# The features' stage as one straight pipeline, and the ternary weights made in the cross attention

## The chip, the cores and the metric

The kernel runs on one core of a Trainium2 chip. The metric is the device time of one execution in microseconds (us). The engines are PE (matrix products and transposes), DVE (vector), ACT (activations), POOL (GpSimd) and SP, which here only issues DMAs and waits; DVE, ACT and POOL work on tiles of 128 partitions.

## What is computed

A decoder layer on x (2 batches x 2048 tokens x 512, f32) with a context of 2 x 77 tokens:

```python
# 1. tree attention: 16 heads, 5 sigmoids a token and head; causal
paths = sigmoid(x @ Wp + bp)
sim = cumprod(pq * pk + (1 - pq) * (1 - pk), -1).sum(-1) / 5
x = layernorm(x + (softmax(sim) @ (x @ Wv)) @ Wo)
# 2. cross attention over the 77 rows of the context
q, k, v = x @ Wq + bq, ctx @ Wk + bk, ctx @ Wv2 + bv
x = layernorm(x + softmax(mask(q @ k.T / sqrt(32))) @ v @ Wo2 + bo)
# 3. feed-forward; w_gate, w_up: 2048 x 512, w_down: 512 x 2048
def bitlinear(x, w):
    s = 1 / mean(abs(w))                      # ternary weights
    wq = clip(round(w * s), -1, 1) / s
    sx = 127 / max(abs(x), -1)                # rows of x to 8 bits
    return (clip(round(x * sx), -128, 127) / sx) @ wq.T
x = layernorm(x + bitlinear(silu(bitlinear(x, w_gate)) * bitlinear(x, w_up), w_down))
```

## The kernel before

Four stages follow each other, with a barrier of all engines between blocks. Every engine's row of instructions is written by hand and runs in order; semaphores tie them together.

*Keys and values of the context* (`cross_keys_values`, lines 172 to 246): PE turns ctx, then makes `xkeyT` and `xvalue`. SP issues its loads and, behind them, the first loads of the next stage (`load_next`).

*Features' stage* (`features_and_values`): x is taken in 8 chunks of 512 rows, the two batches in turn, with a loop over pairs. A chunk has 4 tiles of 128 rows. For each tile PE turns x (line 390), ACT keeps it (478), PE projects it on Wv and Wp (400), ACT and DVE evict values and logits (485, 597, 598). For each chunk ACT takes tanh (516), DVE builds 32 products, scales them to features and splits these in two f16 parts (610 to 620), PE turns the parts (444), ACT evicts them to `featT` (523). SP stores values and features to DRAM, `v_d` and `feat_d` (361, 365). `featT` has one buffer, and a chunk's stores must have landed before `stored` is raised.

Between these, `schedule` places the three weight matrices of the feed-forward, one in each pass of the loop. POOL loads a matrix in four tiles `natural` (547), DVE sums magnitudes (569), PE adds them over the partitions (436), DVE makes mean and scale (577 to 580), ACT rounds (490), DVE clamps to -1..1 in bf16 (587, 588), PE turns 64 blocks (414), and ACT evicts them to `ternaryT` (497).

*Tree attention* (`tree_attention`): 8 items of 4 heads. At its start SP loads the four chunks of item 0 from `feat_d` and `v_d` (`load`, lines 765 to 769), each with seven DMAs, then the weights of the next stage.

*Cross attention* (`cross_attention`): 8 units of 512 rows, as a list of jobs, the `course`. Every engine walks over the same list and does its part of each job, so the list sets the order everywhere. `start()` opens it, `phase(u)` is one steady unit, in which units u - 1, u and u + 1 overlap, and `close(u)` ends it. The jobs of a unit: `load`, `scale` (993), `cap` (the mask, 1386 and 1387), `out` (1189, evicted at 1339), `norm1`, `turn` (1219), `bias` (POOL, 1295), `query` (1223), then for each of 4 tiles `scores` (PE 1229; DVE 1368, 1372, 1373), `exp` (ACT 1255), `invert` (DVE 1379, 1380; POOL 1301), `softT` (PE 1233, ACT 1267), `weigh` (1238), `out2` (1189), then `norm2` and `store`. Jobs of narrow results take turns in three PSUM banks; `scores` and `softT` share the other four.

*Feed-forward* (`feed_forward`): 32 tiles against `ternaryT`.

## Time and profile before

| | us |
|---|---|
| median of 3 runs | 1695.65 (1695.14 to 1700.3) |
| the profiled execution | 1697.47 |
| its span | 1695.6 |

| stage | starts at | ends at |
|---|---|---|
| constants, keys and values of the context | 0 | 25 |
| features' stage | 25 | 250 |
| tree attention | 250 | 830 |
| cross attention | 831 | 1339 |
| feed-forward | 1340 | 1695 |

| busy in the span | PE | DVE | ACT | POOL |
|---|---|---|---|---|
| us | 1570.9 | 1369.3 | 965.3 | 301.0 |
| share | 93% | 81% | 57% | 18% |

A stage ends when all engines have left it, so the engine that is busy nearly all the time in a stage sets its length, and idle time of another engine costs nothing unless that engine waits for it. A timeline gives the start of each run of equal instructions, its length, its engine and line, and in brackets how long the engine had been idle and what ended that.

### The profile page before, as it was taken

The numbers are of one execution on the slowest core, as the hardware profiler recorded it, in microseconds if no ns is written. First come the engines' busy times: TensorE is split into PE (matmuls) and PEld (weight loads), VectorE is DVE, ScalarE is ACT, GpSimd is POOL, SyncE is SP. The second block draws the span as 40 slices with busy tenths as digits, with TensorE's granted clock in tenths as the row PEclk, the third lists the DMA queues.
The fourth block names the chain that finished last, engine by engine and source line by source line (L and its number), as shares of the span: only waits on it lengthen the run. The fifth ranks groups of instructions, "written<-read, shape, count | busy, mean of one in ns | idle before, by whom it ended". The sixth has DMA issues, their size and how long they took to land. (4 is left out here: it accounts for less than half of the span.)

```text
span 1695.6 us, 39222 instructions
## 1 busy us (share of the span) xinstructions
PE 1570.9 (93%) x16225; PEld 846.9 (50%) x16254; DVE 1369.3 (81%) x1556; ACT 965.3 (57%) x1102; POOL 301.0 (18%) x324
## 2 busy tenths in 40 slices
PE   7988848999999999999879999999999699999997
PEld 5766634444444444444345555555555344444443
DVE  2877628999999999999648778777877599999995
ACT  1465628999999999999323233323323255544442
POOL 3113000000000000000022132223222124444434
PEclk9999969999999999999889999999998899999999
DMA  7457455426334254441122302331200244544543
GB/s 247 141 179 220 124 140 155 108 54 134 81 88 108 54 134 120 99 108 54 37 80 79 104 36 69 103 89 41 79 26 1 84 100 113 112 117 112 116 110 80
DMA packets 213372, 171.00 MB, mean 101 GB/s; under 512 B 100044, under 2 KB 173772, under 8 KB 213222
## 3 DMA queue, kind: packets, MB, share of 16 engines
q1 hardware_dynamic: 209381, 156.23, 35.9%
q0 software_dynamic: 3840, 12.59, 2.5%
q8 instruction: 117, 1.92, 0.5%
q14 instruction: 34, 0.27, 0.1%
HBM read 105.33 MB, written 42.47 MB: 87 GB/s over the span
## 5 line engine op out<-in xcount | busy, mean ns | idle before, releaser
L893 ACT ACTIVATE probs<-psum 128x1024 f32<-128x1024 f32 (+1 forms) x576 | 524.5, 1001 | 51.6 <-PE psum L823 25.0
L935 DVE TENSOR_TENSOR sums<-sums,probs 128x2048 f32<-128x2048 f32 (+2 forms) x224 | 414.5, 1851 | 20.4 <-ACT probs L893 1.3
L823 PE MATMUL psum<-queryT,keyT 128*32 128x512 f16 (+3 forms) x5120 | 334.5, 349 | 15.9 <-DMA value<-v_d 15.4
L839 PE MATMUL psum<-probs,value 128*32 128x512 f32 (+3 forms) x2560 | 296.6, 530 | 15.2 <-ACT numer L898 13.9
L823 PEld LDWEIGHTS psum<-queryT,keyT 128*32 128x32 f16 x5120 | 155.6, 97 | 212.7 <-issue 112.7
L1529 PE MATMUL psum<-ternaryT,xqT 128*128 128x512 bf16 x1011 | 226.0, 380 | 16.2 <-DMA xqT<-xq 12.7
L1560 ACT ACTIVATE hid<-psum,undo 128x512 f32<-128x512 f32 x128 | 87.4, 684 | 156.6 <-PE psum L1529 156.6
L1529 PEld LDWEIGHTS psum<-ternaryT,xqT 128*128 128x128 bf16 x1024 | 100.3, 98 | 138.2 <-DMA xqT<-xq 13.2
L1287 POOL TENSOR_TENSOR rstd<-moments,eps 128x4 f32<-128x4 f32 x16 | 3.2, 199 | 811.5 <-DVE moments L1345 811.5
L400 PE MATMUL psum<-w_vz,xT 128*128 128x296 f32 x512 | 135.7, 419 | 5.5 <-ACT xT L478 5.4
L1189 PE MATMUL psum<-xw_o,cT 128*128 128x512 f32 x256 | 121.9, 620 | 0.7 <-ACT cT L1269 0.7
L1537 PE MATMUL psum<-ternaryT,hqT 128*128 128x512 bf16 x496 | 116.6, 383 | 5.1 <-DMA hqT<-hq 4.3
L1189 PE MATMUL psum<-xw_o,tree_ctxT 128*128 128x512 f32 x256 | 118.6, 615 | 2.3 <-PEq L670 2.3
L1301 POOL TENSOR_TENSOR soft<-soft,inv 128x1232 f32<-128x1232 f32 x32 | 72.7, 2272 | 242.4 <-DVE inv L1380 242.4
L935 DVE TENSOR_TENSOR sums<-probs 128x2048 f32<-128x2048 f32 (+1 forms) x48 | 105.6, 2200 | 12.3 <-ACT probs L893 12.3
L1223 PE MATMUL psum<-resT,xw_q 128*128 128x512 f32 x256 | 113.2, 595 | 0.7 <-ACT resT L1262 0.7
L400 PEld LDWEIGHTS psum<-w_vz,xT 128*128 128x128 f32 x512 | 95.8, 192 | 34.8 <-ACT xT L478 7.4
L839 PEld LDWEIGHTS psum<-probs,value 128*32 128x32 f32 x2560 | 77.4, 110 | 61.8 <-ACT probs L893 24.7
L1654 DVE SCALAR_TENSOR_TENSOR hid<-psum,undo,hid 128x512 f32<-128x512 f32 x128 | 95.4, 746 | 15.3 <-PE psum L1529 12.0
L1267 ACT ACTIVATE softT<-psum 77x2048 f32<-77x2048 f32 x32 | 59.8, 1868 | 83.0 <-PE psum L1233 82.9
L827 PE MATMUL psum<-identity,causal 128*32 128x128 f16 x2048 | 103.3, 220 | 2.4 <-issue 2.4
L1255 ACT ACTIVATE soft<-soft 128x1232 f32<-128x1232 f32 x32 | 39.3, 1229 | 98.4 <-DVE soft L1373 98.4
(117 smaller groups left out, 2030.3 us busy)
## 6 DMA issues: line engine op xcount, KB each, us to landing
keyT<-feat_d SPq DMA_DIRECT2D x128, 128.0 KB, 3.0
queryT<-feat_d SPq DMA_DIRECT2D x64, 256.0 KB, 4.7
xs<-in_x SPq DMA_DIRECT2D x8, 1024.0 KB, 6.1
v_d<-vs SPq DMA_DIRECT2D x32, 256.0 KB, 6.2
feat_d<-featT SPq DMA_DIRECT2D x8, 1024.0 KB, 4.4
value<-v_d SPq DMA_DIRECT2D x32, 256.0 KB, 5.9
ctxT_d<-numer SPq DMA_DIRECT2D x32, 256.0 KB
tree_ctxT<-ctxT_d SPq DMA_DIRECT2D x8, 1024.0 KB, 5.5
```

Of the source, the lines that this page charges most:

```text
L400: last = nc.tensor.matmul(bank[VZ[t % 2][half]][:, 0:HALF], xT[b][:, t, d, :], w_vz[:, d, half * HALF:(half + 1) * HALF], start=(d == 0), ...
L823: last = nc.tensor.matmul(to[k:k + 32, bank, at:at + CH - q0], keyT[:, kt // NT, h, keys:keys + 32], queryT[:, qc, h, q0:CH], start=True, ...
L827: last = nc.tensor.matmul(to[k:k + 32, bank, at:at + P], core.causal[:, k:k + 32], core.identity16[:], start=False, stop=True)
L839: last = nc.tensor.matmul(psum[32 * h:32 * h + 32, NUM, q0:CH], value[:, kt // NT, kt % NT, 32 * h:32 * h + 32], probs[n % RING][:, h, q0:CH],
L893: nc.scalar.activation(into, heads, ACT.Exp, scale=1.0 / DEPTH).then_inc(exped.sem, 1)
L935: nc.vector.tensor_tensor(into[:, :, q0:CH], other[:, :, q0:CH], tile[:, :, q0:CH], ALU.add)\
L1189: last = nc.tensor.matmul(out, of[:, d, t * P:(t + 1) * P], w[:, d, :], start=(d == 0), stop=(d == ND - 1))
L1223: last = nc.tensor.matmul(bank(k), wq[:, d, t * P:(t + 1) * P], xT[:, d, :], start=(d == 0), stop=(d == ND - 1))
L1529: last = nc.tensor.matmul(psum[:, banks[c % len(banks)], :], xqT[n % 2][:, d, :], w[:, d, c * CH:(c + 1) * CH], start=(d == 0), stop=(d == ...
L1537: last = nc.tensor.matmul(psum[:, DOWN[n % 2], :], hqT[n % 2][:, c, :], downT[:, c, :], start=(c == 0), stop=(c == NI - 1))
L1560: nc.scalar.activation(hid[n % 2][:, c * CH:(c + 1) * CH], psum[:, GATE[c % 2], :], ACT.Silu, scale=undo[n % U][:, 0:1]).then_inc(silu_don ...
L1654: nc.vector.scalar_tensor_tensor(out=part, in0=psum[:, UP[c], :], scalar=undo[n % U][:, 1:2], in1=part, op0=ALU.mult, op1=ALU.mult).then_i ...
```

## The change

1. **Features' stage.** The loop over pairs is gone: 8 chunks stand in a straight row, batch 0's four first. SP issues the first loads in the block of the constants, x's first tile ahead of the weights. PE's row is: turn tile g + 1, project tile g, and in each chunk's tiles 2 and 3 two tiles each of the feature transposes of the chunk before. `featT` and `vs` have two buffers, each with a semaphore of its own. DVE's features of chunk k stand behind the eviction of the next chunk's first tile.
2. **Keys and values of the context** are made at the end of this stage, from weights loaded into `xw["o"]` and `xw["q"]`; ACT, not DVE, evicts the keys, one activation for 128 partitions.
3. **Item 0's loads** of the tree attention (`load_item`) stand in the features' stage, chunk c behind the value stores of chunk 4 + c. The tree attention's SP begins with waits for the last two chunks' stores.
4. **The ternary weights** are made in the cross attention. A matrix is taken in 8 parts of 128 x 1024 and fetched twice by SP, once to be summed and once to be rounded, into two buffers. The jobs `sum`, `total`, `round` and `ternary` are placed at 51 marks, in each of which stands one group, and each group ends with the fetch for the group but one behind it. `ternary` ends in a DMA transpose to `ternaryT`, issued by SP. PE has only `total`.
5. **Order in the cross attention.** `bias` follows `turn` sooner, `load` stands before `norm1` of the unit ahead, `scale` follows `query` 2, `unpack` stands before `norm1`.

```diff
-        constants(nc, core)
-        features_and_values(nc, core, x, Wp, bp, Wv, (ctx, Wk, bk, Wv2, bv), (w_gate, w_up, w_down))
+            core.vs = [early_sb(f"vs{n}", [P, NT, D]) for n in range(2)]
+            core.featT = [early_sb(f"featT{n}", [P, H // 2, CH], F16) for n in range(2)]
+            features_and_values(nc, core, x, Wp, bp, Wv, ctx, Wk, bk, Wv2, bv)
+            tree_attention(nc, core, Wo, Wq, bq, Wo2, bo)
...
+        def first_loads(sp):
+            for t in range(NT):
+                sp.dma_start(xs[0][:, t], rows_of(0)[:, t]).then_inc(tile_loaded[t], 16)
+                if t == 0:
+                    sp.dma_start(w_vz[:, :, 0:D], Wv.rearrange("(d p) n -> p d n", p=P)).then_inc(w_loaded, 16)
+                    sp.dma_start(w_vz[:, :, D:D + NZ], Wp.rearrange("(d p) n -> p d n", p=P)).then_inc(w_loaded, 16)
+            sp.dma_start(bp_all[:], bp.rearrange("(a n) -> a n", a=1).broadcast_to([P, NZ])).then_inc(w_loaded, 16)
...
+            load_x(1)
+            load_kv()
+            for k in range(CHUNKS):
+                if k + 2 < CHUNKS:
+                    sp.wait_ge(x_turned, NT * (k + 1))
+                    load_x(k + 2)
+                if k:
+                    store_features(k - 1)
+                store_v(k)
+                if k >= PER_BATCH:
+                    c = k - PER_BATCH
+                    stored_chunks(core, sp, c)
+                    load_item(core, sp, 0, c)
+            store_features(CHUNKS - 1)
...
+            for g in range(TILES):
+                k, t = divmod(g, NT)
+                if g + 1 < TILES:
+                    turn(g + 1)
+                project(g)
+                if k and t == 2:
+                    turn_features(k - 1, (0, 1))
+                elif k and t == 3:
+                    turn_features(k - 1, (2, 3))
+            context_keys()
+            context_values()
+            turn_features(CHUNKS - 1, range(NT))
...
+            for k in range(CHUNKS):
+                own = Chain(dve, dve_chain, LINKS, k)
+                for t in range(1, NT):
+                    keep_vz(k * NT + t)
+                products(k, own)
+                if k + 1 < CHUNKS:
+                    keep_vz((k + 1) * NT)
+                features(k, own)
...
-            for c in range(QC):
-                load(0, c)
-
+            for k in range(B * QC - 2, B * QC):
+                stored_chunks(core, sp, k)
...
+            fetches = [("fetch", n, s, again) for n in range(len(weights)) for again in range(2) for s in range(PARTS)]
+            for r, (_, n, s, again) in enumerate(fetches):
+                if again:
+                    yield READY, [("round", n, s)]
+                    yield WEIGHTS, [("ternary", n, s)] + fetches[r + 2:r + 3]
+                else:
+                    yield READY, []
+                    yield WEIGHTS, [("sum", n, s)] + fetches[r + 2:r + 3]
+                if (s, again) == (PARTS - 1, 0):
+                    yield READY, []
+                    yield WEIGHTS, [("total", n)]
...
+            jobs = [("scores", u, 0), READY, ("exp", u, 0), WEIGHTS, ("out2", u - 1, 1), ("softT", u - 1, 3),
+                    ("invert", u, 0), READY, ("out2", u - 1, 2), ("weigh", u - 1, 3), ("scores", u, 1),
+                    ("out2", u - 1, 3), WEIGHTS, ("norm2", u - 1), ("store", u - 1), ("exp", u, 1), READY,
+                    ("invert", u, 1), WEIGHTS, ("out", u + 1, 0), ("out", u + 1, 1), ("softT", u, 0),
+                    ("out", u + 1, 2), ("weigh", u, 0), ("out", u + 1, 3), READY, WEIGHTS, ("load", u + 2),
+                    ("norm1", u + 1), ("softT", u, 1), READY, ("out2", u, 0), ("scores", u, 2), ("weigh", u, 1),
+                    ("turn", u + 1, 0), ("turn", u + 1, 1), WEIGHTS, ("turn", u + 1, 2), ("turn", u + 1, 3),
+                    ("exp", u, 2), ("bias", u + 1), READY, ("invert", u, 2), ("scores", u, 3), WEIGHTS,
+                    ("exp", u, 3), ("query", u + 1, 0), READY, WEIGHTS, ("query", u + 1, 1), ("query", u + 1, 2),
+                    ("scale", u + 2), ("invert", u, 3), ("softT", u, 2), ("query", u + 1, 3), ("weigh", u, 2),
+                    ("cap", u + 2)]
...
+                elif kind == "ternary":
+                    n, s = job[1:]
+                    ternary_made.wait(sp, k, job)
+                    first = s * BLOCKS * P
+                    sp.dma_start_transpose(core.ternaryT[:, n, first:first + BLOCKS * P].rearrange(
+                        "p (c r) -> p c r", r=P), ternary[s % 2][:]).then_inc(ternary_turned[s % 2].sem, 16)
```

Three places show what moves. First PE's row at the end of the features' stage and the first scores, before:

```order
L400 MATMUL psum<-w_vz,xT 128x296 x8
L444 MATMUL psum<-identity,parts 128x128 x16
L400 MATMUL psum<-w_vz,xT 128x296 x8
L444 MATMUL psum<-identity,parts 128x128 x48
L265 UNCONDITIONAL_BRANCH
L805 UNCONDITIONAL_BRANCH
L823 MATMUL psum<-queryT,keyT 32x512 x4
```

and now:

```order
L321 MATMUL psum<-w_vz,xT 128x296 x8
L332 MATMUL psum<-identity,parts 128x128 x16
L342 MATMUL psum<-identity,ctx_rows 128x77 x8
L352 MATMUL psum<-ctx_turned,xw_o 128x154 x16
L362 MATMUL psum<-xw_q,ctx_turned 77x512 x8
L332 MATMUL psum<-identity,parts 128x128 x32
L206 UNCONDITIONAL_BRANCH
L679 UNCONDITIONAL_BRANCH
L697 MATMUL psum<-queryT,keyT 32x512 x4
```

The context's products (342 to 362) stand between the last projection and the last chunk's feature transposes.

Second, SP's row in a chunk of batch 1 in the changed kernel; before, the seven loads of an item's chunk stood behind the barrier only:

```order
L261 DMA xs<-in_x 128x4x512
L283 DMA feat_d<-featT 128x8x512
L276 DMA v_d<-vs 128x4x128 x4
L509 DMA keyT<-feat_d 32x4x512 x4
L512 DMA queryT<-feat_d 64x4x512 x2
L513 DMA value<-v_d 128x4x128
```

The loads for item 0 (509 to 513) stand behind the chunk's value stores and ahead of the next load of x.

Third, DVE's row in a steady phase of the cross attention, from the scores of a unit's last tile to the mask's cap, before:

```order
L1368 TENSOR_TENSOR soft<-psum,cap 128x1232
L1372 TENSOR_REDUCE top<-soft 128x16
L1373 TENSOR_TENSOR soft<-soft,top 128x1232
L993 TENSOR_TENSOR tree_ctxT<-tree_ctxT,tree_inverse 128x2048
L1379 TENSOR_REDUCE total<-soft 128x16
L1380 RECIPROCAL inv<-total 128x16
L1386 TENSOR_SCALAR cap<-mask_in 128x308
L1387 TENSOR_SCALAR cap<-cap 128x308
```

and now:

```order
L1366 TENSOR_TENSOR soft<-psum,cap 128x1232
L1370 TENSOR_REDUCE top<-soft 128x16
L1371 TENSOR_TENSOR soft<-soft,top 128x1232
L1322 TENSOR_SCALAR ternary<-natural 128x1024
L1323 TENSOR_SCALAR ternary<-ternary 128x1024
L1322 TENSOR_SCALAR ternary<-natural 128x1024
L1323 TENSOR_SCALAR ternary<-ternary 128x1024
L867 TENSOR_TENSOR tree_ctxT<-tree_ctxT,tree_inverse 128x2048
L1377 TENSOR_REDUCE total<-soft 128x16
L1378 RECIPROCAL inv<-total 128x16
L1384 TENSOR_SCALAR cap<-mask_in 128x308
L1385 TENSOR_SCALAR cap<-cap 128x308
```

Two groups of the weights (1322, 1323) stand ahead of the scaling and of the sum for the division.

## Rows read from the trace of the kernel before

**Rows 1.** busy time in stretches: start:end, length, us and count by engine, PE clock, DMA

```profile
0.00:25.00 25.00, 14.02 (x56) 9.01 (x56) 10.69 (x38) 0.00 (x0) 1.34 (x12) 1.00 0.70 241
25.00:225.00 200.00, 175.42 (x1062) 135.98 (x1062) 130.51 (x180) 106.42 (x137) 38.75 (x48) 0.98 0.55 165
...
900.00:1260.00 360.00, 359.41 (x2658) 205.00 (x2660) 281.61 (x386) 117.71 (x124) 96.63 (x54) 1.00 0.25 71
1260.00:1345.00 85.00, 68.27 (x560) 39.75 (x555) 56.22 (x73) 26.09 (x25) 20.71 (x13) 0.88 0.10 33
```

**Rows 2.** timeline of the start: start, us, engine, line, operation [idle before]

```profile
6.61 1.29 PE L210 MATMUL psum<-identity,ctx_rows 77*128 77x77 f32 x8 [6.61 <-DMA ctx_rows<-in_ctx]
...
8.34 2.21 SPq L285 DMA_DIRECT2D bp_all<-in_L_attn_bp  x1
...
27.04 5.95 PE L400 MATMUL psum<-w_vz,xT 128*128 128x296 f32 x16 [0.43 <-ACT xT L478]
```

**Rows 3.** loads by name, KB each, median us from issue to landing

```profile
natural<-in_L_ffn_w_gate POOLq DMA_DIRECT2D x16, 256.0 KB, 5.4
...
bp_all<-in_L_attn_bp SPq DMA_DIRECT2D x1, 40.0 KB, 9.6
```

**Rows 4.** timeline of PE in the features' stage

```profile
51.53 0.60 PE L390 MATMUL psum<-identity,xs 128*128 128x128 f32 x4
...
60.49 1.06 PE L444 MATMUL psum<-identity,parts 128*128 128x128 f16 x16
61.39 4.21 PE L400 MATMUL psum<-w_vz,xT 128*128 128x296 f32 x16
```

**Rows 5.** timeline from the features' stage to the tree attention

```profile
235.31 0.37 SPq L365 DMA_DIRECT2D feat_d<-featT  x1
240.37 1.78 SPq L765 DMA_DIRECT2D keyT<-feat_d  x4
...
249.61 0.62 PE L823 MATMUL psum<-queryT,keyT 128*32 128x512 f16 x4 [15.38 <-DMA value<-v_d]
```

**Rows 6.** groups by line, count, busy, mean ns, idle before, of the engines ACT and PE

```profile
L1189 PE MATMUL psum<-xw_o,tree_ctxT 128*128 128x512 f32 x256 | 118.6, 615 | 2.3 <-PEq L670 2.3
...
L523 ACT ACTIVATE featT<-psum 128x1024 f16<-128x1024 f16 x32 | 30.6, 1019 | 8.7 <-PE psum L444 8.5
...
L223 PE MATMUL psum<-wv,ctx_turned 128*77 128x512 f32 x16 | 7.0, 592 | 0.0
...
L217 PE MATMUL psum<-ctx_turned,wk 128*128 128x154 f32 x32 | 5.9, 355 | 3.0 <-DMA bk_col<-in_L_xattn_bk 3.0
```

**Rows 7.** the same view, the weights' work on DVE

```profile
L569 DVE TENSOR_REDUCE row_sums<-natural 128x1 f32<-128x2048 f32 x12 | 27.1, 2276 | 0.0
...
L587 DVE TENSOR_SCALAR ternary<-natural 128x2048 bf16<-128x2048 f32 x12 | 14.9, 1245 | 0.0
...
L588 DVE TENSOR_SCALAR ternary<-ternary 128x2048 bf16<-128x2048 bf16 x12 | 8.6, 716 | 0.4
```

**Rows 8.** timeline of DVE in the cross attention, one place in two successive phases

```profile
977.04 1.44 DVE L1379 TENSOR_REDUCE total<-soft 128x16 f32<-128x1232 f32 x1 [1.22 <-ACT soft L1255]
...
1036.31 1.44 DVE L1379 TENSOR_REDUCE total<-soft 128x16 f32<-128x1232 f32 x1 [1.22 <-ACT soft L1255]
```

**Rows 9.** waits in the cross attention: who for whom, us in total, times, longest

```profile
DVE res L1357 <- POOL rstd L1290: 22.2, 15, 1.6
DVE total L1379 <- ACT soft L1255: 20.9, 16, 1.4
```

**Rows 10.** POOL and DVE at one moment, and the source line's min/median/max ns

```profile
978.85 2.38 POOL L1301 TENSOR_TENSOR soft<-soft,inv 128x1232 f32<-128x1232 f32 x1 [7.45 <-DVE inv L1380]
...
979.15 2.25 DVE L1387 TENSOR_SCALAR cap<-cap 128x308 f32<-128x308 f32 x1
...
L1387 DVE TENSOR_SCALAR cap<-cap x8: 320/2247/2247, 837.6 to 1216.2; 128x308 f32<-128x308 f32 x8
```

**Rows 11.** timeline of PE in the close of the cross attention

```profile
1282.51 5.89 PE L1189 MATMUL psum<-xw_o,cT 128*128 128x512 f32 x8
```

More of the change, by code:

```diff
@@ L364, in store @@
                 dst = core.feat_d[b * H:(b + 1) * H].rearrange("(g a) s f (i t) -> i (a s f) g t", a=2, t=CH)
[L365 to L374 removed]
+                sp.dma_start(dst[i], featT[k % 2][:]).then_inc(core.f_stored[k % 2], FS)
@@ L536, in _ @@
[L536 to L549 removed]
+                                         ACT.Copy).then_inc(f_kept, 1)
@@ L1057, in cross_attention @@
         rstd = [sb(f"rstd{n}", [P, NT]) for n in range(2)]
+        natural = [sb(f"natural{n}", [P, BLOCKS * P]) for n in range(2)]
+        ternary = [sb(f"ternary{n}", [P, BLOCKS * P], BF16) for n in range(2)]
+        row_sums = sb("row_sums", [P, PARTS])
+        mean, scale = sb("mean", [P, 1]), sb("scale", [P, 1])
         psum = core.psum
-        WIDE, ROUND_ROBIN = ("scores", "softT"), ("out", "out2", "turn", "query")
-        BY_DVE, BY_ACT = ("out", "out2", "scores"), ("turn", "query", "softT", "weigh")
@@ new lines, in with_weights @@
+        def with_weights(course):
+            groups, out = weight_jobs(), []
+            for job in course:
+                if job in (READY, WEIGHTS):
+                    place, jobs = next(groups)
+                    assert place == job
+                    out += jobs
+                else:
+                    out.append(job)
+            assert next(groups, None) is None
+            return out
+        def start():
+            return [("scale", 0), ("load", 0), ("cap", 0), ("out", 0, 0), ("out", 0, 1), ("out", 0, 2),
+                    ("out", 0, 3), ("unpack",), ("fetch", 0, 0, 0), ("fetch", 0, 1, 0), ("load", 1), ("norm1", 0),
+                    ("turn", 0, 0), ("turn", 0, 1), ("turn", 0, 2), ("turn", 0, 3), ("bias", 0), ("query", 0, 0),
+                    READY, ("query", 0, 1), WEIGHTS, ("scale", 1), READY, ("query", 0, 2), WEIGHTS, READY,
+                    ("query", 0, 3), ("cap", 1), WEIGHTS]
@@ L1106, in cross_attention, with fetch_loads @@
         assert B == 2 and NT == 4 and QUADS == 4
-        course = start() + [job for u in range(UNITS - 2) for job in phase(u)] + close(UNITS - 1)
+        course = with_weights(start() + [job for u in range(UNITS - 2) for job in phase(u)] + close(UNITS - 1))
+        def fetch_loads(job):
+            return max(1, BLOCKS * P // weights[job[1]].shape[0])
         def kinds(*names, by=1):
@@ L1180, in _ @@
                 take(k, job)
+            for turned in ternary_turned:
+                sp.wait_ge(turned.sem, 16 * PARTS // 2 * len(weights))
         @block.tensor
@@ L1305, in _ @@
                 take(k, job)
-        LINKS = {"out": 3, "out2": 3, "norm1": NT - 1, "norm2": NT - 1, "scores": 1, "invert": 1, "cap": 1, "scale": 0, "unpack": 0}
+        LINKS = {"out": 3, "out2": 3, "norm1": NT - 1, "norm2": NT - 1, "scores": 1, "invert": 1, "cap": 1, "scale": 0, "unpack": 0, "sum": 0,
+                 "total": 2, "ternary": 1}
         def links(job):
```

676 lines of the change are left out of this document (293 added, 383 removed).

## The prediction

> **What bounds the kernel now.** I read the stretches first: what each engine did in each stage, and whether PE left time. In the features' stage PE is busy for 175.4 of 200 us, in the cross attention for 359.4 of 360 us, DVE for 281.6 of those 360, at a granted clock of 1.00 there [rows 1]. So PE bounds both stages that the change touches, and the reader is to see two kinds of time: work that PE does beside its projections, and holes. The features' stage begins late, since its first projection starts at 27.04 us, behind the block of the context's keys and values [rows 2]. It ends with a hole: the last features are issued to DRAM at 235.31, the first load of keys goes out at 240.37 and PE's first scores start at 249.61 [rows 5]. Between, two tiles take 8.96 us of PE (51.53 to 60.49), so 4.48 each, and the features' transposes of two tiles 0.90 (60.49 to 61.39) [rows 4].
>
> **The start.** The change issues x's first tile, the two weights, three more tiles and bp at once, beside the making of the constants. Before, ten loads stand ahead, bp's load is issued at 8.34 and takes 9.6 us to land [rows 2, 3]. What PE must have is now 1 + 1 + 0.2 MB; the first 25 us moved 241 GB/s [rows 1], which makes 9.3 us, and the first bytes need some time before that: PE's first use of any load comes at 6.61 today, behind constants that the new loads don't wait for [rows 2], so it is less than that; I take 2.7, an estimate, and let the first projection start at 12 us. Bounds: 9 (a rate above the mean) and 16 (bp, the last of them, issued by 6.5, of which its own issue takes 2.2, and landing as slowly as its 9.6). The first tile's products alone took 5.95 us [rows 2], 6.2 with what is turned among them, instead of 4.48; I let that stay.
>
> **The tiles.** 192 ternary transposes and their evictions leave the stage, and with them DVE's 12 sums and 12 pairs. What is left for PE: 31 tiles of 4.48 = 138.9, and 13 pairs of features' transposes of 0.90 = 11.7. DVE was busy for 130.5 us in the stretch of 200 [rows 1], of which 27.1 + 14.9 + 8.6 were the weights' [rows 7]; 80 are left, 10 for a chunk of 19.7. ACT has four evictions of featT of 1.0 a chunk [rows 6], and 106.4 of 200 us in all with the weights' work in it. Neither can take the place of PE, and the order puts a chunk's feature transposes three tiles (some 14 us) behind its last projection, which covers DVE's 10 and the wait for one eviction between them. I put nothing more here; a wait of 0.9 us a chunk, as PE's room allows, would make +6. The last projection then ends at 12 + 6.2 + 138.9 + 11.7 = 168.8 us. DMA moves 3 MB a chunk, from the fifth chunk on 4.3 MB with the first item's loads: 4.3 MB in 19.7 us is 218 GB/s, under the 241 of rows 1. These loads sit in SP's queue behind the v stores that wait for the end of the chunk; the next x load behind them has more than a chunk of lead.
>
> **The tail.** PE used to end the stage on DVE's last features, and then on the loads. Now the context's keys and values fill it: two feature transposes 0.9, turning and evicting the context until 4 us, keys 4 to 6 (5.9 of busy in rows 6, of which part was at low clock), values 7.0, then four evictions of featT of 1.0 and 0.5 ahead of them. That is 20 us, and the change of blocks costs 2.3, as it does for PE at the next border [rows 6]. Scores then start at 168.8 + 22.3 = 191.1, as all of the first item's loads but the last chunk's have landed and those of the last are needed late. Before they started at 249.61: **58.5 us are gained**. Bounds: 50 (start at 16, +6 of waits in the tiles) and 64 (start at 9, keys at full clock, no loss at the border). The tree attention itself is untouched, and I cost it at nothing: nothing in it is moved, and the stores and weight loads of SP follow as they did.
>
> **The cross attention takes the weights.** PE gets three tiny products and nothing else; the turning is done by 24 DMA transposes from SP. DVE gets 24 sums of half the old shape, 2.276/2 plus a little of fixed time, 1.2 each, and 24 pairs, (1.245 + 0.716)/2 plus the same, 1.1 each [rows 7]; ACT 24 roundings of 1.0, of which it works 20 in 60 today (117.7 of 360) [rows 1]. There are 7 groups in each of six phases, 3 in the start, 6 in the close. A phase lasts 59.27 us (977.04 to 1036.31) [rows 8]; the stretch holds 6.07 of them, so DVE idles for (360 - 281.6)/6.07 = 12.9 us in each. The seven groups add 7 x 1.17 = 8.2. Most stand where DVE waits today: behind scores, while ACT takes the exponentials (20.9 us of waits in all), and ahead of a normalisation, while POOL takes the root (22.2 in all) [rows 9]. Over 8 units that is 5.4 us a phase, and four groups fill 4.8 of it. Three groups, 3.4 us, are left, and one more cost: DVE's single-source operations can be held by POOL. The cap's second pass takes 320 ns when POOL is idle and 2247 in most phases, ending with POOL's multiplication [rows 10]. One ternary pair behind an "invert" and one beside the moved bias would wait some 2 us, in half of the phases' groups: +2 a phase. So 5.4 us must go into the other 7.5 us of idle. Bounds for PE: 0 a phase (it fits) and 5.4 (none does). I take 1.2, near the lower end, as 7.5 is more than 5.4, but above it, since PE's bank for the next scores is freed only shortly before it is wanted. Six phases make 7, the close with six groups 2, where PE idles already; the start 0, since DVE waits there for PE. **9 us are given back**, bounds 0 and 39. The natural loads now stand in SP's queue, each two jobs ahead, and behind them stand the unit's loads and stores; with 8.5 us between groups I cost that at nothing, and if that cover is gone it is rival (d).
>
> The Trainium skill (page "SBUF — State Buffer", section "Who interferes with whom") says that a tensor_scalar in a mode with two ports and a GpSimd operation lock each other out for a whole instruction, and that tensor_reduce never takes part. The trace agrees for the cap (2247 against 320 ns). By that rule the 24 sums are free of POOL and the 24 pairs are not, which leaves the sum as it is; were the sums held too, the two extra microseconds of a phase would be four, and the bound 39 would be 51.
>
> **Sum.** The profiled execution took 1697.5 us, 1.8 above the median of the runs. 1697.5 - 58.5 + 9 = 1648.0; less 1.8 that is **1646 us**.
>
> **Rivals.** (a) *The weights hide wholly*: groups fit the gaps, 0 given back, or the start is at the lower bound: 1637. For it, the 12.9 us of idle; against it, PE never idles, so there is no slack in its row. (b) *PE's waits cost clock*: in the close, where PE has waits, the granted clock is 0.88 on the mean [rows 1], and eight products of 512 columns took 5.89 us, where the mean of the group is 118.6/256 x 8 = 3.7 [rows 6, 11]. If each phase got such a stretch of three groups, 6 us on top of 1.2, the phases give back 43 and the time is 1680. If it happens in two or three phases, 1661. (c) *The features' stage keeps a wait*: DMA at 218 GB/s delays loads or x, the gain is 45: 1660. (d) *Slower than before*: the natural loads come late. Sums and roundings wait in the rows of DVE and ACT for a load that is issued only two jobs ahead, behind SP's waits and 24 transposes. From 49.5/51 = 1.0 us of PE's wait a group on nothing is gained; at 1.3 us it is 1646 - 9 + 66 = 1703. Against it, a quarter of a weight's old load landed in 5.4 us [rows 3] where 8.5 are to be had; only groups that stand close together, as the two in the third row of the order, could be late. (e) *The start or the tail does not move*, as a load or the border of a block holds PE: first scores at 215, 1670; nothing in the rows speaks for it.
>
> **How the numbers follow.** Forecast 0.52 (its own 1638 to 1655); (a) 0.18; (b) 0.10, (c) 0.10, (d) 0.04, (e) 0.06. The range 1632 to 1668 leaves out the strong form of (b), (d), most of (e), and holds the bounds 50 and 64 of the gain with small give-backs. A difference of 0.3%, 5 us, is about what a measurement can tell from none: faster 0.95, same 0.01, slower 0.04.
>
> **What would show it.** First projection near 12 us, first scores near 191, tiles of 4.4 to 4.5 us without gaps. In the cross attention: DVE over 90% busy, its waits on ACT and POOL for exponentials and roots nearly gone, phases of 60 to 61 us, PE clock at 1.00. Wrong would be: pauses of PE over 2 us a phase, scores that start after 200, or waits of DVE on the natural loads.

## The result, and the profile after

| | before | after |
|---|---|---|
| median, us | 1696.49 (1695.14 to 1700.3, 4 runs) | 1669.51 (1668.78 to 1675.43, 4 runs) |
| ratio to before | 1 | 0.9845, 95% interval 0.9817 to 0.9873 |
| profiled execution | 1697.47 | 1675.43 |
| first scores of the tree attention | 249.61 | 187.09 |
| tree attention, from there to the first product of the cross attention | 581.4 | 579.1 |
| cross attention, from there to the first product of the feed-forward | 514.9 | 557.7 |

The kernel became 27 us faster, where 50 were forecast, and the time lies 1.5 us outside the range. The first half came as told; the cross attention gave back 42.8 us in the profiled execution. That one was 5.9 us above its median; the ladder of runs below makes it 37 by the medians. A part of the miss was made good by luck: the first half gained 62.5 us where 58.5 were forecast, and the tree attention was 2.3 us shorter, for which I have no cause (in the runs below its end lies 3 us apart from one execution to another).

Busy time in stretches, of the changed kernel (columns as in [rows 1]):

```profile
0.00:25.00 25.00, 15.10 (x58) 11.53 (x59) 1.46 (x11) 4.50 (x7) 1.33 (x12) 1.00 0.78 249
25.00:187.00 162.00, 156.27 (x895) 121.14 (x894) 85.41 (x126) 64.27 (x108) 0.00 (x0) 1.00 0.58 169
830.00:1190.00 360.00, 332.40 (x2332) 187.53 (x2331) 316.36 (x402) 123.18 (x129) 92.53 (x49) 0.95 0.54 135
```

PE works 156.3 of 162 us in the features' stage at clock 1.00, where it was 175.4 of 200 [rows 1]. In the cross attention it fell from 359.4 of 360 to 332.4, at clock 0.95 (the stretch begins 16 us before the first phase; in 846 to 1206 it is 338.5, at 0.96). DVE went from 281.6 to 316.4, 88%, not over 90 as the forecast asked; PE, which was full, has the holes. DMA went from 71 to 135 GB/s.

PE's timeline at the start, which answers [rows 2, 4]:

```profile
10.98 1.11 PE L310 MATMUL psum<-identity,xs 128*128 128x128 f32 x4 [4.70 <-DMA bp_all<-in_L_attn_bp]
11.89 6.00 PE L321 MATMUL psum<-w_vz,xT 128*128 128x296 f32 x16
...
18.16 4.15 PE L321 MATMUL psum<-w_vz,xT 128*128 128x296 f32 x16
...
22.15 0.60 PE L310 MATMUL psum<-identity,xs 128*128 128x128 f32 x4
22.59 4.15 PE L321 MATMUL psum<-w_vz,xT 128*128 128x296 f32 x16
```

The first projection starts at 11.89, the first tile takes 6.27 us (to 18.16) and every other 4.43 us (18.16 to 22.59). The end of the stage, which answers [rows 5, 6]:

```profile
164.74 1.66 PE L321 MATMUL psum<-w_vz,xT 128*128 128x296 f32 x6
...
170.08 4.44 PE L352 MATMUL psum<-ctx_turned,xw_o 128*128 128x154 f32 x32 [2.25 <-ACT ctx_turned L414]
174.35 7.03 PE L362 MATMUL psum<-xw_q,ctx_turned 128*77 128x512 f32 x16
...
187.09 0.62 PE L697 MATMUL psum<-queryT,keyT 128*32 128x512 f16 x4 [2.61 <-ACTq L42]
```

The last projection ends at 166.4, the context's products fill the time in which DVE makes the last features, and scores start 20.7 us later. The wait of 15.38 us for a load has gone.

In the cross attention, PE at the borders of its parts. L1185 with x24 are the first three queries of a unit; they stand once a phase:

```profile
766.15 15.87 PE L1145 MATMUL psum<-xw_o,tree_ctxT 128*128 128x512 f32 x32 [2.28 <-PEq L558]
...
845.40 0.60 PE L1156 MATMUL psum<-row_sums,ones 128*128 128x8 f32 x2 [6.12 <-DVE row_sums L1301]
845.85 13.54 PE L1185 MATMUL psum<-resT,xw_q 128*128 128x512 f32 x24
...
1242.41 11.55 PE L1185 MATMUL psum<-resT,xw_q 128*128 128x512 f32 x24
...
1323.89 6.34 PE L1527 MATMUL psum<-ternaryT,xqT 128*128 128x512 bf16 x23 [13.05 <-DMA xqT<-xq]
```

From 766.15 to 845.85, the start, are 79.7 us (before 74.3, from 831.00 to 905.33); the six phases to 1242.41 take 396.6, 66.1 each, where one took 59.27 [rows 8]; from there to the feed-forward at 1323.9 are 81.5 (before some 85). The loss is in the phases, 41 us, and in the start, where the pause of 6.12 us at the first `total` stands. The third `total` has such a pause too: at 1176.43, in the phases, PE waits 5.54 us for a query's bank that DVE's work on the `total` still holds (`PE psum L1185 <- DVE dequant` below).

Two places in one phase show how a pause comes about. First POOL, DVE and ACT:

```profile
1036.62 4.52 POOL L1263 TENSOR_TENSOR res<-res,bo_all 128x2048 f32<-128x2048 f32 x1 [5.45 <-PE psum L1181]
...
1038.08 4.35 DVE L1371 TENSOR_TENSOR soft<-soft,top 128x1232 f32<-128x1232 f32 x1
...
1042.46 1.23 ACT L1217 ACTIVATE soft<-soft 128x1232 f32<-128x1232 f32 x1 [5.24 <-DVE soft L1371]
```

The bias is POOL's addition of two SBUF tiles, and DVE's subtraction at line 1371 also reads two. It begins while POOL is at work, ends 1.3 us after POOL (1041.14) and takes 4.35 us. Of the 32 subtractions seven run beside the addition in this way. Each of the seven ends 1.29 to 1.30 us after it, and together they take 34.1 us, where seven others take 10.1. The source line shows the spread:

```profile
L1371 DVE TENSOR_TENSOR soft<-soft,top x32: 1441/1442/5502, 810.6 to 1286.0; 128x1232 f32<-128x1232 f32 x32
```

Then SP, ACT and PE, some 5 us on:

```profile
1043.65 6.22 SPq L1119 DMA_TRANSPOSE ternaryT<-ternary  x1
...
1049.92 0.58 SPq L1112 DMA_DIRECT2D natural<-in_L_ffn_w_up  x1
...
1051.09 3.40 SPq L1119 DMA_TRANSPOSE ternaryT<-ternary  x1
...
1051.86 3.67 PE L1185 MATMUL psum<-resT,xw_q 128*128 128x512 f32 x8 [1.76 <-ACT qT L1233]
...
1054.54 0.58 SPq L1112 DMA_DIRECT2D natural<-in_L_ffn_w_up  x1
1056.43 1.15 ACT L1223 ACTIVATE natural<-natural,scale 128x1024 f32<-128x1024 f32 x1 [4.72 <-DMA natural<-in_L_ffn_w_up]
...
1060.54 1.94 PE L1200 MATMUL psum<-softT,xvalue 77*32 77x128 f32 x32 [5.01 <-ACT softT L1235]
...
1062.41 2.01 PE L1191 MATMUL psum<-xkeyT,qT 32*128 32x77 f32 x32
```

PE's wait of 1.76 us comes from the late subtraction: the exponentials and the query's eviction stand behind it. The other has another cause. The transpose behind the unit's loads takes 6.22 us to issue, the fetch behind it is issued at 1049.92 and lands at 1056.43, ACT waits for it for 4.72 us, and behind this rounding in ACT's row stand the evictions of queries and softT. PE waits 5.01 us for softT, and then 32 products of 77 columns that take 1.13 us at full clock take 2.01 (granted clock 0.50, its lower level, from 1060.5 to 1064.5). The waits of the stage, which answer [rows 9]:

```profile
DVE ternary L1322 <- ACT natural L1223: 14.8, 4, 6.6
...
DVE res L1355 <- POOL rstd L1258: 9.6, 12, 1.5
...
PE psum L1185 <- DVE dequant L1311: 5.5, 1, 5.5
...
ACT natural L1223 <- DMA natural<-in_L_ffn_w_up: 4.7, 1, 4.7
...
DVE total L1377 <- ACT soft L1217: 2.0, 2, 1.4
```

The waits for roots and exponentials fell from 43.1 to 11.6, as was foretold. The groups by line, which answer [rows 7]:

```profile
L1371 DVE TENSOR_TENSOR soft<-soft,top 128x1232 f32<-128x1232 f32 x32 | 70.1, 2192 | 1.1
...
L1301 DVE TENSOR_REDUCE row_sums<-natural 128x1 f32<-128x1024 f32 x24 | 29.1, 1219 | 3.2 <-DMA natural<-in_L_ffn_w_gate 2.5
...
L1322 DVE TENSOR_SCALAR ternary<-natural 128x1024 bf16<-128x1024 f32 x24 | 16.7, 694 | 15.5 <-ACT natural L1223 14.8
...
L1323 DVE TENSOR_SCALAR ternary<-ternary 128x1024 bf16<-128x1024 bf16 x24 | 16.0, 668 | 0.8
```

The weights' own work was well priced: a sum 1.22 us (1.2 was taken), a pair 1.36 (1.1 was taken). The first operation of the pair always took its 0.69 us; the second ran 5.8 us over its minimum of 426 ns in all. The subtraction was not priced at all: 70.1 us in 32, where it was 50.5 before.

### The profile page after: what moved, and what is told of

The parts are those of the page before. It is cut to its first block and busy times, and to the rows that moved or that the text cites. A ratio compares the mean times of both kernels' runs of the same rounds, so it can differ in the third digit from the quotient of the medians.

```text
span 1673.6 us, 38485 instructions
## 1 busy us (share of the span) xinstructions
PE 1559.4 (93%) x16033; PEld 836.0 (50%) x16062; DVE 1390.8 (83%) x1557; ACT 948.2 (57%) x1100; POOL 266.9 (16%) x276
## 5 line engine op out<-in xcount | busy, mean ns | idle before, releaser
L1185 PE MATMUL psum<-resT,xw_q 128*128 128x512 f32 x256 | 122.3, 634 | 13.7 <-ACT qT L1233 7.5
```

Of the source, the lines that this page charges most:

```text
L1185: last = nc.tensor.matmul(bank(k), wq[:, d, t * P:(t + 1) * P], xT[:, d, :], start=(d == 0), stop=(d == ND - 1))
```

## The experiments

All ratios are to the kernel before on the same chips, whose median lay between 1696.6 and 1698.1 us; a thousandth is 1.7 us. The question: what are the 37 us? T1: fetches late in SP's row. T2: the moved bias. T3: the weights' work on DVE itself. The diffs show the lines that matter; a run that leaves out the fetches also fills their buffers with a constant and fixes the mean. The intervals make a difference between two runs uncertain by some 4 to 6 us (an estimate, from the root of the sum of the squares of their half widths).

**One, the bias back.**

```diff
-                    ("exp", u, 2), ("bias", u + 1), READY, ("invert", u, 2), ("scores", u, 3), WEIGHTS,
+                    ("exp", u, 2), READY, ("invert", u, 2), ("scores", u, 3), WEIGHTS,
...
-                    ("cap", u + 2)]
+                    ("cap", u + 2), ("bias", u + 1)]
```

> One job moves: POOL's `bias` of a steady phase goes back from its place behind exp(u, 2) to the end of the phase, behind `cap`, where it stood before the change; the weights' groups stay. The changed kernel has a median of 1669.5 us. Theory T1 (the natural fetches stand late in SP's row, ACT and DVE wait for them, and what is queued behind them on ACT is late for PE): nothing moves, 1666 to 1673. Theory T2 (the moved bias holds DVE's subtraction at line 1371, 4.35 us instead of 1.44, once or twice a phase): line 1371 returns from a mean of 2.19 us to 1.6, DVE has 18 us more in six phases, and PE's pauses behind DVE go, 1655 to 1664.

Measured: 0.9803 (0.9787 to 0.9820), 1665.5 us. Line 1371 has a mean of 1.71 us: in four phases a subtraction still runs beside the addition, for 2.7 us. PE's pauses behind qT are gone, and those at the first and third `total` fell from 6.12 and 5.54 to 2.98 and 1.48 us. But behind softT there are now four pauses where there were two. T2 holds for a part, 7 us, a little less than it had promised. What is left, in ACT's row and PE's (the fetch was issued at 1037.65, behind a unit's loads and a transpose, and took 8.0 us to land):

```profile
1045.64 1.15 ACT L1223 ACTIVATE natural<-natural,scale 128x1024 f32<-128x1024 f32 x1 [3.45 <-DMA natural<-in_L_ffn_w_up]
...
1049.75 1.08 PE L1200 MATMUL psum<-softT,xvalue 77*32 77x128 f32 x32 [2.83 <-ACT softT L1235]
```

**Two, the fetch ahead of the transpose.**

```diff
-                    yield WEIGHTS, [("ternary", n, s)] + fetches[r + 2:r + 3]
+                    yield WEIGHTS, [("ternary", n, s)] + fetches[r + 2:r + 3] + [("send", n, s)]
```

SP issues the transpose at `send`, no longer at `ternary`.

> In SP's row only: behind each `ternary` the next natural fetch is issued first and the DMA transpose of the finished part behind it (it was the other way round); all else as in the changed kernel, 1669.5 us. T1 (the transposes, of which the first behind a unit's loads took 6.22 us to issue, make the fetches late): ACT's wait of 4.7 us at 1056 and DVE's of 6.55 us go down by 3 to 6 us each, and the time by 5 to 12, to 1658 to 1664. T2 (bias): no change, 1666 to 1673. T3 (it is the weights' work on DVE itself, some 8 us a phase, that has no room): no change either.

Measured: 0.9830 (0.9806 to 0.9855). The pause behind softT at 1060 is gone, those behind qT stay (1.7 to 2.0 us in four phases). The interval overlaps with the changed kernel's, so T1 in this form is not borne out: 2.5 us, not told from nothing.

**Three and four, without fetches, and without the weights.**

```diff
                 elif kind == "fetch":
+                    return
```

> Leaves out the fetches of the three weights: the two natural buffers hold a constant written once by POOL, and the mean is set to a constant, so the output of the feed-forward is not the layer's. Sums, totals, roundings, ternary pairs and the 24 DMA transposes stay where they are. T1 (the fetches' lateness is the main cost): no wait of ACT or DVE on natural is left, PE's pauses behind qT and softT go and its clock stays at 1.00, 1645 to 1655. T2 and T3 (DVE's held and added work): at most 5 us less than the 1669.5 of the changed kernel, 1664 to 1670.

```diff
-                    yield WEIGHTS, [("sum", n, s)] + fetches[r + 2:r + 3]
+                    yield WEIGHTS, []
...
-                    yield WEIGHTS, [("total", n)]
+                    yield WEIGHTS, []
```

> Leaves out nearly all of the weights' work in the cross attention: no fetch, sum, total, ternary pair or transpose. At the place of each of the 24 roundings ACT writes one part of ternaryT from another weight, about as long and without a wait, so the output of the feed-forward is not the layer's. The order of all other jobs is that of the changed kernel. It gives the full price of the weights in this order of jobs. By the reading of the two traces (cross attention 42.8 us longer in the profiled runs, 36 by the medians) it is 1633, range 1628 to 1640. By the prediction's term (9 us given back) it would be 1660, and the rest would lie in the new order of jobs, which stays here.

Measured: 0.9795 (0.9779 to 0.9811) without fetches, 1663.7 us, at the edge of what T2 and T3 told; with the bias moved, the fetches are worth 8 us. Without the weights 0.9698 (0.9682 to 0.9714), 1647.2 us: 14 us above the 1633 that I expected. So there is a loss that is not the weights'. PE's timeline without them:

```profile
855.21 5.37 PE L1183 MATMUL psum<-resT,xw_q 128*128 128x512 f32 x8 [2.06 <-ACT qT L1230]
...
980.24 3.67 PE L1183 MATMUL psum<-resT,xw_q 128*128 128x512 f32 x8 [2.05 <-ACT qT L1230]
```

The same pause of 2.05 us in each of the six phases, behind ACT's qT, in two of them with low clock behind it (5.37 us for products that take 3.67). It was hidden in the trace of the changed kernel among the others.

**Five to eight: pairs of edits.** Five is one and two together:

> Both earlier edits at once: `bias` at the end of the phase, and each natural fetch issued ahead of the DMA transpose. Alone they gave 0.9803 and 0.9830 of the kernel before (the changed kernel 0.9845). Theory A (two causes that each hold the same PE pauses up: either one alone leaves the pause to the other): together more than the sum of 0.0042 and 0.0015, ratio 0.970 to 0.976, 1647 to 1657 us; PE's pauses behind qT and behind softT both gone. Theory B (the effects are separate and add up): ratio 0.9788, 1662 us. Theory C (the rest is DVE's own added work): 0.980, as with the bias alone.

Measured: 0.9787 (0.9766 to 0.9808), 1661.2 us. Theory A is out: its range ends at 0.976, below the interval, and together the edits give no more than apart. B (0.9788) and C (0.980, as with the bias alone) both lie in the interval, so this run does not tell whether the earlier fetch is worth anything. Six is four with the bias back:

> Leaves out the weights' work as before (24 ACT operations of the same length fill ternaryT, so the feed-forward's output is not the layer's), and puts `bias` back to the end of the phase. Without the weights' work the changed order took 1647.2 us, with a pause of PE of 2.05 us at the queries of each phase, behind ACT's qT. If the moved bias makes that pause (it holds DVE's subtraction for the last tile, so exp, and the eviction behind it on ACT, come late): all six pauses go, 6 x 2.05 = 12.3, 1633 to 1637 us, and the cross attention is as long as before the change. If it is exp(u, 3), now ahead of the first query's eviction, that makes the pause: no change, 1647.

Measured: 0.9627 (0.9606 to 0.9649), 1632.8 us, as the first case has it. The line of the subtraction by groups, first with the moved bias, then with the bias back, both without weights:

```profile
L1370 DVE TENSOR_TENSOR soft<-soft,top 128x1232 f32<-128x1232 f32 x32 | 70.7, 2210 | 1.1
```

```profile
L1370 DVE TENSOR_TENSOR soft<-soft,top 128x1232 f32<-128x1232 f32 x32 | 49.8, 1557 | 1.1
```

20.9 us of DVE, 3.5 in each of six phases, and with it PE's six pauses. The stage is then as full as before the change:

```profile
830.00:1190.00 360.00, 360.00 (x2620) 204.25 (x2620) 279.08 (x386) 137.80 (x144) 97.90 (x56) 1.00 0.26 74
```

So without the weights the moved bias costs 12 us (0.0071), with them 7; that the weights' pauses cover the rest is my reading and not shown. The chain: POOL's bias holds the subtraction of tile 2, so scores and exp of tile 3 are late, and behind exp(u, 3) on ACT now stands the first query's eviction, for whose bank PE's last query waits. The other changes of the order cost nothing: a phase takes 59.27 us as before, and from the first product of the cross attention to the feed-forward there are 508.3 us, 6.6 fewer than before.

Seven is three with the bias back:

> Leaves out the fetches (the natural buffers hold a constant, the mean is a constant, so the feed-forward's output is not the layer's) and has `bias` at the end of the phase; sums, roundings, ternary pairs, totals and transposes stay. Against the run with the bias back alone (0.9803) it gives the price of late fetches once the bias no longer hides it. If the fetches make PE's pauses behind softT (2.9, 1.6, 2.8, 1.8 us with low clock behind them): 0.971 to 0.974, 1650 to 1654 us. If DVE's added work makes them: 0.979 to 0.981.

Measured: 0.9741 (0.9716 to 0.9767), the first case: 10 us for the fetches. Eight moves the first `total` one job on:

```diff
+            out.remove(("total", 0))
+            out.insert(out.index(("query", 1, 0)) + 1, ("total", 0))
```

> As the kernel with both edits, and in addition the first matrix's `total` stands one job later, behind query(1, 0). Before that PE waits there for DVE's last sum (6.12 us in the changed kernel, 2.98 with the bias back), since the sum stands in DVE's row behind the softmax of the tile. Expected: that pause gone, 3 us less than with both edits; 0 if PE then waits at the next query for the bank of the total instead.

Measured: 0.9815 (0.9794 to 0.9836), no gain, and not told from a loss. The pause at the total is gone and stands at the next query, longer than it was (2.58 with both edits):

```profile
853.80 6.63 PE L1187 MATMUL psum<-resT,xw_q 128*128 128x512 f32 x8 [3.81 <-ACT qT L1235]
```

**Nine, also without transposes.** As seven, and DVE writes `ternaryT` itself:

```diff
-                    out = ternary[s % 2]
+                    out = core.ternaryT[:, n, s * BLOCKS * P:(s + 1) * BLOCKS * P]
```

> As the run without fetches and with the bias back (0.9741), and in addition without the 24 DMA transposes: DVE's second ternary operation writes its part of ternaryT itself, so the feed-forward's output is not the layer's. Only the engines' own work for the weights is left: 24 sums, 24 roundings, 24 ternary pairs, three totals. Without any of it the time is 0.9627, with all of it and the bias back 0.9803. If the engines' work is the larger part of what is left: 0.973 to 0.975, 17 us or more for the work and nothing for the transposes. If the transposes hold SP, and behind it the unit's loads: 0.966 to 0.970.

Measured: 0.9726 (0.9705 to 0.9747). The transposes are not told from nothing (0.0015); the engines' own work costs 0.0099, 17 us. Its windows:

```profile
830.00:1190.00 360.00, 351.79 (x2541) 199.26 (x2540) 323.62 (x434) 137.21 (x141) 98.66 (x53) 0.99 0.25 71
```

DVE is busy for 324 of 360 us, 45 more than in run six, and PE lacks 8, while DVE still has 36 free.

**Ten, the sums on ACT.**

```diff
-                    nc.vector.tensor_reduce(row_sums[:, s:s + 1], natural[s % 2][:], AX_X, ALU.add,
-                                            apply_absolute_value=True).then_inc(summed.sem, 1)
+                    nc.scalar.activation(natural[s % 2][:], natural[s % 2][:], ACT.Abs,
+                                         accum_out=row_sums[:, s:s + 1]).then_inc(summed.sem, 1)
```

> Bias back and fetch first (0.9787), and in addition the 24 sums of magnitudes are made by ACT (activation Abs with its accumulator into row_sums) instead of DVE, at the same places of the order. DVE, busy for 316 of 360 us there, is relieved of 24 x 1.22 = 29 us; ACT, busy for 131 of 360, gets 24 x 1.2. If DVE's load is what makes PE's pauses: 6 to 12 us less, 0.972 to 0.975, 1649 to 1655. If it is the place of the work in rows that run in order (ACT now waits for the fetch, with evictions behind it): 0.978 to 0.983, no gain or a small loss.

Measured: 0.9773 (0.9758 to 0.9788), 1658.9 us, the fastest kernel with the whole computation, 11 us under the changed one. Against run five (0.9787) it isn't told from no gain:

```profile
830.00:1190.00 360.00, 344.99 (x2518) 196.15 (x2517) 294.16 (x407) 149.58 (x171) 96.70 (x51) 0.99 0.55 138
```

DVE is 22 us lighter in the stretch and PE has 345.0, where run five had 343.7. The 6 to 12 us of the first case are out, so DVE's load as such is not what holds PE here. But ACT got the work in exchange (149.6 us, where it had 131.1), so this run does not show that the places in the rows are the cause; it only fits that.

**Eleven, item 0's loads behind the border again.**

```diff
                     stored_chunks(core, sp, c)
-                    load_item(core, sp, 0, c)
```

and `load_item(core, sp, 0, c)` for the four chunks at the start of the tree attention.

> Undoes one part of the features' stage in the changed kernel (0.9845): the four chunks of loads for item 0 of the tree attention stand at the start of the tree attention again, ahead of its weight loads, not behind the value stores of chunks 4 to 7. Everything else as changed. If the early loads are what closed the border: first scores 187.1 + 10 to 15 us, as before the change the first load was issued at 240.37 and the scores came at 249.61; 0.990 to 0.994, 1681 to 1687. If the loads were hidden anyway behind the context's products: no change.

Measured: 0.9925 (0.9901 to 0.9948), 13.6 us more than with the early loads. Timeline at the border:

```profile
185.80 0.36 SPq L283 DMA_DIRECT2D feat_d<-featT  x1
190.75 1.75 SPq L508 DMA_DIRECT2D keyT<-feat_d  x4
...
199.19 0.62 PE L698 MATMUL psum<-queryT,keyT 128*32 128x512 f16 x4 [14.65 <-DMA value<-v_d]
```

PE waits 14.65 us again for the loads, and scores start 12.1 us later.

**Twelve, fetches by POOL.** As ten, with the job `fetch` in POOL's row:

```diff
-                        sp.dma_start(natural[s % 2][:, first:first + BLOCKS // loads * P].rearrange(
+                        nc.gpsimd.dma_start(natural[s % 2][:, first:first + BLOCKS // loads * P].rearrange(
```

> As the kernel with the bias back, the fetch ahead of the transpose and the sums on ACT (0.9773), and in addition the natural fetches are issued by POOL, not by SP, at the same places of the order; SP keeps the transposes, the unit's loads and the stores. If what is left of the fetches' price (10 us between the kernels with and without them) is their place behind SP's transposes and loads: ACT's waits on natural go, and the time falls by 4 to 10 us, 0.971 to 0.975, 1649 to 1655. If it is the landing of the data itself beside the unit's loads (natural lands in 2.7 to 15 us): no change, 0.976 to 0.979. If POOL, which now waits for each ternary pair and issues 60 DMAs, gets late with its multiplications of the softmax: slower, 0.980 or more.

Measured: 0.9904 (0.9880 to 0.9927), 22 us slower than ten. A moment of it:

```profile
1040.55 22.79 SPq L1101 DMA_TRANSPOSE ternaryT<-ternary  x3
...
1040.82 0.93 POOL L1270 DMA_DIRECT2D natural<-in_L_ffn_w_up  x1 [9.84 <-DVE ternary L1322]
...
1059.75 1.15 ACT L1212 ACTIVATE natural<-natural,scale 128x1024 f32<-128x1024 f32 x1 [11.13 <-DMA natural<-in_L_ffn_w_up]
...
1063.86 1.93 PE L1182 MATMUL psum<-softT,xvalue 77*32 77x128 f32 x32 [10.52 <-ACT softT L1224]
```

The fetch is issued at 1040.82, beside the transpose and not 6 us behind it, and ACT has it only at 1059.75; one landing took 18.9 us, and PE waited 10.52. An issue costs POOL 0.75 us (256 KB) or 0.93 (512 KB), with 64 of them, and POOL waits in order for each ternary pair (119.7 us in 22 waits). A fetch can thus be late without standing in SP's row. But this run also changes the queue and POOL, so it does not show what makes the fetches of the other runs late.

**Thirteen and fourteen: what is in the rest.** Thirteen is run one without the transposes, fetches kept:

> As the run with the bias back (0.9803), fetches and all engine work kept, without the 24 DMA transposes: DVE's second ternary operation writes its part of ternaryT itself, unturned, so the feed-forward's output is not the layer's. Without fetches the transposes cost 0.0015 only (0.9741 and 0.9726). Theory A (the two kinds of DMA collide: in the run with POOL's fetches, one issued at 1040.8 us landed after 18.9 us, while three transposes and a unit's 2.5 MB of loads were under way): with fetches the transposes cost most of what the fetches seem to cost, and the time is 0.973 to 0.976, 1651 to 1657; natural lands in 6 us at most. Theory B (the fetches' own 24 MB beside the unit's loads are enough): 0.979 to 0.981, no change, landings up to 15 us stay.

Measured: 0.9792 (0.9768 to 0.9817), no difference from 0.9803: theory B. The landings without any transpose, then those of the changed kernel:

```profile
DMA to landing us min/median/max: 2.7/3.9/14.2
```

```profile
DMA to landing us min/median/max: 2.7/3.8/15.0
```

The long ones are the fetches behind a unit's loads, which are 1024 KB each for tree_ctxT and x_in, 4 x 256 for tree_inverse and 154 for the mask: 3.2 MB (the expectation has 2.5). The longest of both kernels, 15.0 and 14.2 us, is one fetch in the start, issued at 791 and 793 us behind the loads of unit 1; in the changed kernel DVE waited 1.5 us for it. In the phases the fetch behind the loads took up to 8.0 us in the changed kernel and 8.5 to 10.3 in run thirteen, so it lands late without any transpose too. Fourteen is run nine without sums and totals:

```diff
-                    yield WEIGHTS, [("sum", n, s)] + fetches[r + 2:r + 3]
+                    yield WEIGHTS, []
...
-                    yield WEIGHTS, [("total", n)]
+                    yield WEIGHTS, []
```

> As the run with only the engines' own work (0.9726), and in addition without the 24 sums of DVE and the three totals; mean and scale are constants, and the feed-forward's output is not the layer's. Left are 24 roundings on ACT and 24 ternary pairs on DVE (24 x 1.12 = 27 us of DVE). None of DVE's part is 0.9627. If a microsecond of DVE's work costs the same wherever it is: sums and pairs share the 17 us by 29 to 27, 0.967 to 0.968, 1641 to 1643. If the pairs are the dear part, as they also wait for ACT's rounding and stand where exp and softT follow: 0.970 to 0.973. If the sums and the totals with PE's waits are: 0.963 to 0.965.

Measured: 0.9685 (0.9672 to 0.9698). The pairs cost 0.0058, 10 us, the sums and totals 0.0041, 7 us: between the first and the second case, near a sharing by load.

The ladder, each step against the one above it. A step is what the work costs on top of those above; in another order it can come out otherwise, as the bias does (12 or 7) and the fetches (10.5, or 8 with the bias moved).

| in the cross attention | ratio | step, us |
|---|---|---|
| nothing of the weights but ACT's 24 writes, bias back (six) | 0.9627 | |
| + ternary pairs (fourteen) | 0.9685 | 10 |
| + sums and totals (nine) | 0.9726 | 7 |
| + transposes (seven) | 0.9741 | 2.5, not told from 0 |
| + fetches (one) | 0.9803 | 10.5 |
| + bias moved (the changed kernel) | 0.9845 | 7 |
| sum | | 37 |

## Why the prediction was wrong

*The start: right.* 12 us forecast, 11.89 measured, and for the first tile 6.2 and 6.27. What PE waited for was bp, the last of the first loads.

*The tiles: right.* 4.48 us forecast, 4.43 measured, and the last projection ended at 166.4, not 168.8. No chunk kept a wait, DMA at 169 GB/s on the mean; rival (c) is out.

*The tail: right.* 22.3 us forecast, 20.7 measured. The early loads alone are worth 13.6 us of the 62.5 that were gained; 58.5 had been forecast, inside 50 to 64. Rival (e) is out.

*The cross attention: here it failed.* The step is "9 us are given back, bounds 0 and 39". It measured 37 by the ladder and 42.8 in the profiled execution. In its parts:

- "Six phases make 7" took 5.4 us of DVE's work a phase to fit into 7.5 of idle, at a price of 1.2. The engines' work alone costs 17. It has room by the sum (36 us of DVE idle are left in run nine) but not where it stands: rows run in order, so a piece delays the exp, softT or bank behind it. In run nine, from the first `total` to the end of the phases, PE waits 3.5 us for softT, 4.1 at two `total`s and 5.2 for DVE's evictions and scores, where run six has 0.6 in all. Some 56 us of DVE cost PE 17, three tenths of each. Which pieces stand badly was not tried by moving them, so that part is argued. Half of that work taken off DVE (run ten) freed next to nothing; it then stood in ACT's row.
- "DVE's single-source operations can be held by POOL ... +2 a phase" named the wrong operations. The step rested on the cap of [rows 10] alone. What was held is the subtraction with two inputs in SBUF, 3.5 us a phase without the weights, and the job that did it was costed with the ternary pairs in mind. It costs PE 12 us without the weights and 7 with them. The sign was there in the trace of the kernel before, POOL and DVE at one moment:

```profile
981.19 4.59 POOL L1295 TENSOR_TENSOR res<-res,bo_all 128x2048 f32<-128x2048 f32 x1
...
985.50 1.58 DVE L1373 TENSOR_TENSOR soft<-soft,top 128x1232 f32<-128x1232 f32 x1
```

The subtraction starts 0.28 us ahead of the bias's end and takes 1.58 us, not 1.44; five of its 32 are such, and a sixth, in the close (at 1268.38), took 5.11 us beside an addition that began 0.7 us ahead of it: the full price stood in the trace once. The Trainium skill (page "SBUF — State Buffer", section "Who interferes with whom") says that a DVE instruction with two SBUF inputs contends with a GpSimd instruction that reads SBUF. I had taken from that section only the sentence on tensor_scalar; the runs agree with the other one, 4.35 us for 1.44.
- "With 8.5 us between groups I cost that at nothing" was wrong by 10 us. Rival (d) had the mechanism and its chain, ACT's waits with evictions behind them, but as something for each of 51 groups; it hits the one or two groups behind a unit's loads. The median landing, 3.8 us, was well inside the cover; behind a unit's loads it was up to 8.0 in the phases of the changed kernel and 8.5 to 10.3 in run thirteen, and the issue itself stood up to 6 us behind a transpose. Whether the unit's loads, put elsewhere, would free them has not been tried.
- Rival (b), clock lost behind PE's waits, came in part: the clock was 0.95 in the phases, and the time lies between its two forms, 1661 and 1680. It goes with the pauses and has no price of its own in the ladder.
- "PE gets three tiny products and nothing else" put the `total`s at nothing. Two of the three had a pause in front of or behind them, 6.12 and 5.54 us, the second in the phases; most of both went with the bias put back (2.98 and 1.48) and none without the fetches (5.99 and 5.54), so they are in part the bias's price.
- The close and the start: 2 and 0 were told. The close became 3.5 us shorter, the start 5.4 longer, with the first `total`'s pause in it. That pause is the wait for a sum which in DVE's row stands behind the softmax; run eight only moved it.

What was to show the forecast right did so for the first half. Of the marks for it wrong, pauses over 2 us a phase appeared, and waits on the natural loads too, but more on ACT (11.0 us in four) than on DVE (2.5 in two, both in the start).

## What to carry to other kernels

Idle time of an engine that works in order is not a store to be filled: price each inserted piece by what stands behind it in that row until the next thing that the bounding engine waits for, and expect a part of it to show (three tenths here). When a POOL operation is moved, look at every DVE instruction that will run beside it, those with two SBUF inputs first, and compare the mean and the maximum with the minimum of each source line. For a transfer take the landing behind the largest load, not the median; and take added work out again in steps, as the full price of the moved bias could be seen only with the weights gone.

## What the hardware did that I had not expected

- A two-input subtraction on DVE that starts beside POOL's two-input addition ends 1.3 us behind it, however early it started: 4.26 to 5.50 us instead of 1.44 in the seven cases of the changed kernel.
- A DMA transpose that takes 1.24 us to issue took up to 6.22 in SP's row with 3.2 MB of loads ahead of it, and yet the cost of all 24 is not told from nothing (0.9792 against 0.9803).
- A fetch of 512 KB landed after 3.8 to 15.0 us in the changed kernel. Issued by POOL, beside the transpose, one took 18.9 us.
- PE's clock fell behind pauses of 2 us in two phases of six without weights: eight products in 5.37 us instead of 3.67, at a granted clock of 0.68 over them; behind the other four pauses of the same length it stayed at 1.00.
